# Row scores of 32 queries of four heads in one stationary block, with the query columns stored in block order

**Trace summary.** One profiled execution on the slowest core, in us unless ns is written; L12 is line 12 of the kernel. 1 busy time (PEld: TensorE's weight loads), 2 busy tenths in 40 slices (PEclk: granted clock), 3 DMA queues, 4 the chain that ended last, 5 costly groups with the idle time before them and its releaser, 6 DMA issues.

```text
span 332.7 us, 5087 instructions
## 1 busy us (share of the span) xinstructions
PE 322.1 (97%) x1909; PEld 154.2 (46%) x1909; DVE 223.9 (67%) x376; ACT 162.9 (49%) x284; POOL 102.0 (31%) x137
## 2 busy tenths in 40 slices
PE   7999999998999999899999999999999999999995
PEld 2545444444554455454445445544554454434441
DVE  4679974996455765886787677767876875752114
ACT  1536278767533333664456445544655464453420
POOL 4110003848444444332223222311332232222220
PEclk9999999999999999999999999999999999999999
DMA  7951000263100000010111011101101110000003
GB/s 252 385 213 34 32 32 33 84 186 110 34 0 3 0 0 4 0 48 6 49 50 40 13 49 51 32 20 49 49 21 33 49 44 8 34 4 32 34 33 126
DMA packets 16825, 18.94 MB, mean 57 GB/s; under 512 B 3969, under 2 KB 13185, under 8 KB 16801
## 3 DMA queue, kind: packets, MB, share of 16 engines
q1 hardware_dynamic: 15984, 18.06, 16.7%
q10 hardware_dynamic: 816, 0.56, 0.5%
HBM read 13.23 MB, written 5.37 MB: 56 GB/s over the span
## 4 chain that ended last, share of the span: by engine, by line
PE 79%; DVE 10%; issue 3%; ACT 2%; DMA 2%; SPq 2%; POOL 0%; POOLq 0%; DVEq 0%; ACTq 0%
PE ps L851 16%; PE ps L882 10%; PE ps L942 10%; PE ps L909 9%; PE ps L931 9%; PE ps L785 8%; PE ps L959 6%; DVE negm L685 5%; PE ps L905 4%; PE ps L791 2%; SPq L243 2%; DMA x_sb<-x 1%; DVE xnT L715 1%; PE ps L776 1%; PE ps L868 1%
## 5 line engine op out<-in xcount | busy, mean ns | idle before, releaser
L685 DVE TENSOR_REDUCE negm<-ps 128x4 f32<-128x1024 f32 (+2 forms) x96 | 98.9, 1041 | 23.8 <-PE ps L909 23.8
L851 PE MATMUL ps<-xhl,mgu 128*128 128x512 f16 (+1 forms) x352 | 78.9, 379 | 0.0
L503 ACT ACTIVATE mgu<-ps 128x512 f32<-128x512 f32 x80 | 47.3, 597 | 43.5 <-PE ps L931 42.1
L503 ACT ACTIVATE early<-ps 128x512 f32<-128x512 f32 x80 | 47.3, 597 | 42.6 <-PE ps L931 41.2
L931 PE MATMUL ps<-raw,kstack 98*128 98x512 bf16 x160 | 59.9, 381 | 0.1
L909 PE MATMUL ps<-kstack,raw 96*128 96x256 bf16 (+3 forms) x256 | 56.2, 299 | 0.0
L882 PE MATMUL ps<-mdT,hbuf 128*128 128x512 f16 (+1 forms) x176 | 52.5, 379 | 0.0
L851 PEld LDWEIGHTS ps<-xhl,mgu 128*128 128x128 f16 (+1 forms) x352 | 34.5, 99 | 38.5 <-issue 0.6
L905 PE MATMUL ps<-maskq,identb 128*128 128x128 bf16 (+2 forms) x176 | 42.9, 244 | 1.6 <-DVE negm L685 1.3
L344 POOL TENSOR_SCALAR_AFFINE_SELECT mgu<-mgu 128x512 f32<-128x512 f32 x32 | 20.3, 635 | 65.8 <-ACT mgu L503 65.6
L344 POOL TENSOR_SCALAR_AFFINE_SELECT early<-early 128x512 f32<-128x512 f32 x32 | 20.3, 634 | 64.9 <-ACT early L503 64.7
(11 more groups left out here) (92 smaller groups left out, 305.7 us busy)
## 6 DMA issues: line engine op xcount, KB each, us to landing
raw<-q_parts SPq DMA_DIRECT2D x96, 64.0 KB, 2.3
q_parts<-hbuf SPq DMA_DIRECT2D x8, 256.0 KB, 2.3
out<-x_sb SPq DMA_DIRECT2D x8, 256.0 KB, 2.0
early<-wqT SPq DMA_DIRECT2D x1, 1024.0 KB, 7.7
x_sb<-x SPq DMA_DIRECT2D x2, 512.0 KB, 12.2
wo_sb<-woT SPq DMA_DIRECT2D x1, 1024.0 KB, 16.0
q_parts<-hbuf SPq DMA_DIRECT2D x8, 128.0 KB, 1.7
raw<-wg SPq DMA_DIRECT2D x1, 680.0 KB, 9.3
```

Source lines behind the costliest of these rows:

```text
L503: nc.scalar.activation(dst, ps[:, 4 + s % 2, :].rearrange("p (h q) -> p h q", h=GH), ACT.Exp, scale=float(HD) ** -0.5).then_inc(exp_ready, 1)
L685: nc.vector.tensor_reduce(negm[:, g % 2, heads[0]:heads[-1] + 1, t], src, axis=AX.X, op=ALU.max, negate=True).then_inc(rows_used, 1)
L851: last = nc.tensor.matmul(ps[0:rows, bank, :], w[:, c, m * P:m * P + rows], xh[:, c, t], start=c == 0 and h == 0, stop=c == DC - 1 and h == 1)
```

**Starting point.**

| what | value |
|---|---|
| time, median of 3 | 334.32 us (334.25 to 334.7) |
| profiled execution: time, span | 334.44 us, 332.7 us |
| TensorE busy (matmul) | 322.1 us, 97% |
| TensorE weight load busy | 154.2 us, 46% |
| VectorE busy | 223.9 us, 67% |
| ScalarE busy | 162.9 us, 49% |
| granted TensorE clock | 1.0 of full speed |
| row score products, L909 | 256, 56.2 us busy |
| mask products, L905 | 176, 42.9 us busy |
| column score products, L931 | 160, 59.9 us busy |
| maxima on VectorE, L685 | 96, 98.9 us busy, 23.8 us idle before them, waiting for L909 |
| in that, TensorE idle before L905, waiting for L685 | 1.3 us |

**Reference program.**

```python
def attn(x):                                   # x: (2, 512, 512)
    q = (x @ wq_w.T + wq_b).reshape(b, t, 32, 16)
    k1 = x @ wk_w.T + wk_b                     # (b, t, 16), shared by all heads
    v1 = x @ wv_w.T + wv_b
    scores = einsum('bqhd,bkd->bhqk', q, k1) / sqrt(16)
    scores = where(causal, scores, -inf)
    attn = einsum('bhqk,bkd->bqhd', softmax(scores), v1)
    return attn.reshape(b, t, 512) @ wo_w.T + wo_b

def ffn(x):                                    # weights ternary, mixed by an 8x8x8 sign table
    h = silu(oct_ternary_linear(x, w_gate)) * oct_ternary_linear(x, w_up)
    return oct_ternary_linear(h, w_down)

xn = layernorm(x)
out = x + attn(xn) + ffn(xn)
```

**Change tried.** A stationary block of `scores_by_row` now holds 32 queries of all four heads of the group, 128 in all, so its products run over the keys up to the end of a 32 or 64 token block, not of a 128 token tile. There are 16 such products a group, for query block j (j = 0 to 15) over 64(j // 2 + 1) keys, 4,608 columns in all against 5,120. The masks are written by products with `pick`, which repeats 32 mask rows for the four heads: 12 a group, four of 128 columns, four of 64 and four of 32, against 11 with 2,048 columns.

The stack's columns have a new order: head, query within the block, block, with the block innermost. Row block j is therefore every 16th column of the stack (32 bytes apart), and the moving operand of `scores_by_column` is read as head, block, query, where neighbouring queries are 32 bytes apart. ScalarE, VectorE and GpSimd write or read the query parts in this order when they split them. The weights of the query projection and their bias are reordered on the host so that a group's rows are feature by head. The maxima come out of the reduction with the queries on the partitions and 16 blocks along the row, in the stack's order, and go to DRAM from there; the turn on TensorE and the copy out of PSUM are gone. The split of a group's maxima into two bf16 parts moves from the end of one step to just after the second unit of the next. The reductions are 8 a group in 6 units, where they were 6.

```diff
-UNITS = [(1, (0, 1, 2, 3), 2), (0, (0, 1, 2, 3), 4), (2, (0, 1), 1), (2, (2, 3), 1), (3, (0, 1), 1), (3, (2, 3), 1)]
+QB = 32
+QJ = T // QB
+UNITS = [((0, 0, 0), (1, 0, 4 * QB), (2, 1, 0)), ((3, 0, 0),), ((4, 0, 0),), ((5, 0, 0),), ((6, 0, 0),), ((7, 0, 0),)]
+ONE_BANK = 4
...
+        def by_block(tokens):
+            return tokens.rearrange("p (j q) -> p j q", j=QJ)
+
+        def in_order(columns):
+            return columns.rearrange("p (q j) -> p j q", j=QJ)
...
             def load_stack(g):
                 sp.wait_ge(q_out[g // 2], 32)
                 for r, (part, _) in enumerate(PAIRS):
-                    sp.dma_start(
-                        qstack[r * HD:(r + 1) * HD, (g % SLOTS) * GW:(g % SLOTS + 1) * GW].rearrange("d (h t) -> d h t", h=GH),
-                        q_dram[part, (g % GB) * GH * HD:(g % GB + 1) * GH * HD, (g // GB) * T:(g // GB + 1) * T]
-                        .rearrange("(h d) t -> d h t", d=HD)).then_inc(stack_ld[g % 2], 16)
+                    sp.dma_start(qstack[r * HD:(r + 1) * HD, (g % SLOTS) * GW:(g % SLOTS + 1) * GW],
+                                 q_dram[part, g // 2, g % 2 * GH * HD:(g % 2 + 1) * GH * HD]
+                                 .rearrange("(d h) t -> d (h t)", h=GH)).then_inc(stack_ld[g % 2], 16)
 
             def load_maxima(g):
-                sp.wait_ge(mt_read, g + 1)
-                sp.dma_start(m_dram[g], mrows[:, g % 2, :]).then_inc(mrow_st[g % 2], 16)
+                sp.wait_ge(mparts_ready, g + 1)
+                sp.dma_start(m_dram[g].rearrange("r p j -> p r j"), mparts[:, g % 2]).then_inc(mrow_st[g % 2], 16)
                 sp.wait_ge(mrow_st[g % 2], 16 * (g // 2 + 1))
                 sp.dma_start(qstack[BANDS:ROWS, (g % SLOTS) * GW:(g % SLOTS + 1) * GW],
-                             m_dram[g].rearrange("(r s) q -> r (s q)", r=2)).then_inc(mrow_ld[g % 2], 16)
+                             m_dram[g].rearrange("r p j -> r (p j)")).then_inc(mrow_ld[g % 2], 16)
 
             out_t = out.rearrange("(n p) d -> p n d", p=P)
 
...
-            for m in (identf, ident16, identb):
+            for m in (identf, ident16):
                 nc.gpsimd.affine_select(out=m[:], in_=m[:], compare_op=ALU.not_equal, fill=1.0, base=0,
                                         pattern=[[-1, P]], channel_multiplier=1).then_inc(consts, 1)
+            nc.gpsimd.affine_select(out=pick[:], in_=pick[:], compare_op=ALU.not_equal, fill=1.0, base=0,
+                                    pattern=[[0, GH], [-1, QB]], channel_multiplier=1).then_inc(consts, 1)
             nc.gpsimd.affine_select(out=maskq[:], in_=maskq[:], compare_op=ALU.is_ge, fill=MASKED, base=0,
-                                    pattern=[[-1, P]], channel_multiplier=1).then_inc(consts, 1)
+                                    pattern=[[QB, 2], [-1, 2 * QB]], channel_multiplier=1).then_inc(consts, 1)
...
             def q_first(u):
                 act.wait_ge(q_ready, u + 1)
-                nc.scalar.activation(qhigh[:, u, :], ps[:, Q_BANK + u % DC, :], ACT.Identity,
+                nc.scalar.activation(in_order(qhigh[:, u, :]), by_block(ps[:, Q_BANK + u % DC, :]), ACT.Identity,
                                      bias=bq_sb[:, u % DC:u % DC + 1]).then_inc(q1_ready, 1)
...
             def maxima(g, n):
-                t, heads, per = UNITS[n]
-                keys = (t + 1) * P
-                bank = 4 * (g < EARLY) + 2 * (n % 2)
-                banks = slice(bank, bank + len(heads) // per)
                 dve.wait_ge(rows_ready, NU * g + n + 1)
-                if t < 2:
-                    src = ps[:, banks, 0:per * keys].rearrange("p b (h k) -> p (b h) k", h=per)
-                else:
-                    src = ps[:, banks, 0:keys]
-                nc.vector.tensor_reduce(negm[:, g % 2, heads[0]:heads[-1] + 1, t], src, axis=AX.X, op=ALU.max,
-                                        negate=True).then_inc(rows_used, 1)
+                for a, at, col in UNITS[n]:
+                    bank, keys = 4 * (g < EARLY) + 2 * (n % 2) + at, 2 * QB * (a + 1)
+                    if a < ONE_BANK:
+                        src = ps[:, bank, col:col + 2 * keys].rearrange("p (j k) -> p j k", j=2)
+                    else:
+                        src = ps[:, bank:bank + 2, 0:keys]
+                    last = nc.vector.tensor_reduce(negm[:, g % 2, 2 * a:2 * a + 2], src, axis=AX.X, op=ALU.max, negate=True)
+                last.then_inc(rows_used, 1)
 
             def split_maxima(g):
                 dve.wait_ge(rows_used, NU * (g + 1))
                 if g >= 2:
-                    dve.wait_ge(mt_ready, g - 1)
-                flat = negm[:, g % 2].rearrange("p h t -> p (h t)")
+                    dve.wait_ge(mrow_st[g % 2], 16 * (g // 2))
+                flat = negm[:, g % 2]
                 nc.vector.tensor_copy(mparts[:, g % 2, 0, :], flat).then_inc(m1_ready, 1)
                 dve.wait_ge(m1_ready, g + 1)
                 nc.vector.tensor_tensor(mparts[:, g % 2, 1, :], flat, mparts[:, g % 2, 0, :],
                                         ALU.subtract).then_inc(mparts_ready, 1)
-
...
-            def copy_maxima(g):
...
-                if g >= 1 and n == 3:
-                    pe.wait_ge(mt_read, g)
-                t, heads, per = UNITS[n]
-                keys = (t + 1) * P
-                for at in range(len(heads) // per):
-                    bank = 4 * (g < EARLY) + 2 * (n % 2) + at
-                    diag = ps[:, bank, 0:per * keys].rearrange("p (h k) -> p h k", h=per)[:, :, keys - P:keys]
-                    nc.tensor.matmul(diag, identb[:], maskq[:].unsqueeze(1).to_broadcast([P, per, P]),
-                                     start=True, stop=False, skip_group_check=True)
-                    for a in range(per):
-                        at_q = (g % SLOTS) * GW + heads[at * per + a] * T + t * P
-                        last = nc.tensor.matmul(ps[:, bank, a * keys:(a + 1) * keys], qstack[0:BANDS, at_q:at_q + P],
-                                                kstack[0:BANDS, (g // GB) * T:(g // GB) * T + keys],
-                                                start=False, stop=a == per - 1, skip_group_check=True)
+                qs = (qstack[0:BANDS, (g % SLOTS) * GW:(g % SLOTS + 1) * GW]
+                      .rearrange("r (x j) -> r x j", j=QJ))
+                ks = kstack[0:BANDS, (g // GB) * T:(g // GB + 1) * T]
+                for a, at, col in UNITS[n]:
+                    bank, keys = 4 * (g < EARLY) + 2 * (n % 2) + at, 2 * QB * (a + 1)
+                    for odd in range(2):
+                        if a < ONE_BANK:
+                            if not odd:
+                                ends = ps[:, bank, col:col + 2 * keys].rearrange("p (j k) -> p j k", j=2)[:, :, keys - 2 * QB:keys]
+                                nc.tensor.matmul(ends, pick[:], maskq[:], start=col == 0, stop=False, skip_group_check=True)
+                            dst = ps[:, bank, col + odd * keys:col + (odd + 1) * keys]
+                        else:
+                            first = keys - (1 if odd else 2) * QB
+                            nc.tensor.matmul(ps[:, bank + odd, first:keys], pick[:], maskq[:, odd, 2 * QB - (keys - first):2 * QB],
+                                             start=True, stop=False, skip_group_check=True)
+                            dst = ps[:, bank + odd, 0:keys]
+                        j = 2 * a + odd
+                        last = nc.tensor.matmul(dst, qs[:, :, j], ks[:, 0:keys], start=False, stop=True, skip_group_check=True)
                 last.then_inc(rows_ready, 1)
-
...
             def scores_by_column(g, s):
...
-                qs = qstack[:, (g % SLOTS) * GW:(g % SLOTS + 1) * GW].rearrange("r (h q) -> r h q", h=GH)
-                nc.tensor.matmul(ps[:, 4 + s % 2, :].rearrange("p (h q) -> p h q", h=GH), kstack[:, at_k:at_k + P],
-                                 qs[:, :, t * P:(t + 1) * P], start=True, stop=True).then_inc(cols_ready, 1)
+                qs = (qstack[:, (g % SLOTS) * GW:(g % SLOTS + 1) * GW]
+                      .rearrange("r (x j) -> r x j", j=QJ)[:, :, t * TT:(t + 1) * TT])
+                nc.tensor.matmul(ps[:, 4 + s % 2, :].rearrange("p (h j q) -> p h j q", h=GH, j=TT), kstack[:, at_k:at_k + P],
+                                 qs.rearrange("r (h q) j -> r h j q", h=GH), start=True, stop=True).then_inc(cols_ready, 1)
...
-        "wqT": a["attn_wq_w"].T,
+        "wqT": a["attn_wq_w"].T.reshape(D, 2 * DC, GH, HD).transpose(0, 1, 3, 2).reshape(D, D),
```

More of the change, by code:

```diff
@@ L43 @@
 DIAG = [s for s, (kc, t) in enumerate(BLOCKS) if kc == t]
-UNITS = [(1, (0, 1, 2, 3), 2), (0, (0, 1, 2, 3), 4), (2, (0, 1), 1), (2, (2, 3), 1), (3, (0, 1), 1), (3, (2, 3), 1)]
+QB = 32
+QJ = T // QB
+UNITS = [((0, 0, 0), (1, 0, 4 * QB), (2, 1, 0)), ((3, 0, 0),), ((4, 0, 0),), ((5, 0, 0),), ((6, 0, 0),), ((7, 0, 0),)]
+ONE_BANK = 4
+SPLIT_AT = 1
 NU = len(UNITS)
@@ L53 @@
 ROWS_AT = {10 + NU * g + n: (g, n) for g in range(EARLY) for n in range(NU)}
```

(52 more changed lines are left out.)

**Outcome.** New time over old: 1.3909, so slower.

The changed kernel takes 466.0 us (463.37 to 472.19, 4 runs) against 334.34 us: a ratio of 1.3909, 95% interval 1.3847 to 1.3971. It is 132 us slower.

A forecast was written before the change was run, and what follows sets the result against it. TensorE was taken to set the pace in the scores stage: 334.3 - 9 (fewer columns) + 35 (spread column reads) + 7 (strided weights) is 367, put slightly lower at 364 us, range 323 to 376.

The forecast's parts named there:

- The premise: In the stage with the scores TensorE, busy 97% of the span, sets the pace, and VectorE waits for it.
- The strongest way to the other side: Spread reads stream at full rate, only the shortening is left: 326 us; any faster result had chance 0.37.
- the price of a spread column: Column products reading their moving operand 32 bytes apart gain 0.217 us each, 35 us in all.
- the shorter row part: Row scores and masks on TensorE: 1,664 fewer columns a group, 3.4 us before and 2.8 after, 9 us saved over 16 groups.
- the spread weights: Strided weights of the 256 row products, no longer hidden behind short masks, cost an estimated 0.03 us each, 7 us.
- the f32 products: TensorE products of 512 f32 columns, 0.441 us against 0.224 for 16-bit, taken as the charge for a spread read.
- The masks of 32 and 64 columns: Eight new masks can hardly cost less than the 0.06 us of a 128-column one, since each needs its own weights.
- short products: On TensorE short products are spaced 0.08 us, not 0.055, so not all of the 0.7 us a group comes.

The follow-up runs named there:

- the kernel with ten spacings: Changed kernel with a group's ten column products reading 512 columns each at ten different spacings into contiguous PSUM columns; 404.8 us in one execution.

**Why the kernel is slower, and why the prediction was wrong.**

The direction was forecast, the size was not: 364 us with a range to 376 against 466.0 measured. The premise held that TensorE sets the pace of the stage with the scores. The strongest way to the other side, 326 us if spread reads stream at full rate, is ruled out by the 0.90 us that a spread product takes.

**The main cause is the moving operand of the 160 column products, read 32 bytes from one column to the next.** With nothing else changed back, contiguous reads bring the time from 466.0 to 338.67 us. With even the same columns read, but in storage order, in runs of four neighbours, it is 365.9 us. Each product of 512 columns takes 0.90 us of TensorE instead of 0.22, 109 us in all.

**The failing step is the price of a spread column.** The sum was 334.3 less 9 for the shorter row part, plus 35 for the spread reads of the column products, plus 7 for the spread weights, 367 us. The prediction took the 35 from the f32 products, which take 0.441 us where 16-bit ones take 0.224, and charged 0.217 us a product, 35 us in all. That was a ratio of two for twice the bytes of contiguous data; nothing in the trace of before read columns apart, so it bounded nothing. The measured extra is 0.68 us, three times that. Products at ten spacings show its shape (duration of one): 379 ns at 2 bytes, 391 at 4, 614 at 8, 1,064 at 16, and about the same from there to 64. The f32 row was no measure for it.

**The clock was left out.** In the changed kernel's column stage the granted clock averaged 0.89, and 0.80 over its first 172 us, where it had been 1.0. It was at the low level of 1.2 GHz for part of the time, without TensorE having been idle in the stage: what it had been doing was stream spread columns and the products between them. The contiguous products around take 0.85 us a pair instead of 0.43 at that level, the spread ones 0.90 to 0.92 at either. The loss is what contiguous reads gave back beyond the 109 us: 127 - 109, about 18 us. All eight executions of the two kernels in which every column product is spread over 32 bytes had a granted clock of 0.90 to 0.93; no execution of any other had less than 0.978. But such reads do not always go with the low clock: in the changed kernel it was 1.00 over the last 126 us of the same stage, and in the kernel with ten spacings, where six of ten column products have 16 bytes or more between columns, it was 0.80 from 148 to 165 us and 1.00 from there on. So the low clock goes with the spread reads in these runs; what brings it on is open.

**The split of the queries was left out.** It stands ahead of the column stage, and its 16 steps on ScalarE write bf16 values 32 bytes apart: 2,455 ns where one took 687, 2,404 where one took 622. GpSimd's third step went from about 1,160 to 2,424 ns. The chain of work that ended last holds five of these steps of ScalarE, 11.9 us, in the changed kernel, where it held three, 1.8 us, before; and the first column product moved from 137.3 to 148.3 us. With contiguous column reads in both, a contiguous split took the kernel from 338.67 to 324.87 us, 14 us by the medians and 10 by the profiled spans, which had the same granted clock. The prediction read only TensorE's rows.

**The price of the spread weights was about right.** The estimate was 7 us; reading the weights of the row products contiguously instead took 324.87 to 319.55 us, 5.3 us. The weight load lasts 146 ns instead of 98, but most of it lies behind the product before.

**The gain of the shorter row part was put too low.** It was forecast at 9 us, weights apart; with nothing spread anywhere the kernel takes 319.55 us against 334.8 before, 15 us less, and 10 us less with the spread weights in it, where the sum had 2. Two steps of it failed. The masks of 32 and 64 columns were said to cost hardly less than the 0.06 us of one of 128, since each needs weights of its own. With contiguous weights they are spaced 0.03 us from the product that follows. Eight a group in 16 groups at 0.03 us less are about 4 us. And short products were said to be spaced 0.08 us and not 0.055, a misreading of the timeline: four products of 128 columns start at 193.59 us and the next instruction, which turned the maxima, at 193.91, but the four have a merged duration of 0.39 us where one has 0.218, so their starts are 0.057 apart and the rest belongs to the change to that next instruction. The new products of 64 and 128 columns, four a group, are spaced 0.03 and 0.057 us when everything is contiguous, which is about another 2 us over 16 groups.

**Put right, the sum closes.** 367 us, plus 74 for the price of the spread reads (109 for 35), about 18 for the clock and 10 to 14 for the split, less 8 for the row part (a gain of 10 for one of 2), is 461 to 465 us, against 466.0 measured.

The steps from end to end, by medians: 334.8 before; 319.6 with the shorter row part and everything contiguous; 324.9 with the spread weights; 338.7 with the spread split; 466.0 with the spread column reads. In these kernels the contiguous accesses take other queries or keys than the maxima need, and in part than the scores need, so they price the parts and are no replacements. The one kernel here that reads the very columns it should in a better order, in runs of four, takes 365.9 us, and is still 9% slower than before.

**What to carry to other kernels.**

Before an order of storage is chosen for one reader, list every engine that reads or writes the tile and give each its distance between neighbouring elements: here the order served 256 weight loads and taxed 160 moving reads and 24 writes of the split. Where the spread can't be avoided, put it on the weights (5 us here) and walk the moving operand so that a few neighbours come together, since runs of four 16-bit columns cost almost nothing. The order of the results in PSUM must then follow the same walk: writing them 128 bytes apart cost 27 us here. A price that no row of the profile shows deserves a range as wide as the ignorance (this one ended at 376 us): one product with the new access pattern would have told it.

**What the runs showed of the hardware.**

- A moving read of 16-bit columns on TensorE costs by the 16 bytes that it touches. Spaced 16 to 32 bytes, 512 columns take 0.88 to 0.90 us, up to 1.76 ns each, and 0.84 us at 64 bytes. If each 16-byte piece costs 1.76 ns, two columns in a piece (8 bytes apart) make 0.88 ns a column, 0.45 us, and 614 ns was measured against 379, 0.235 more, which fits; four in a piece make 0.44 ns a column, which is near the contiguous pace, and 391 and 397 ns were measured. This is a rule that fits the ten spacings, and no other test of it was made. The Trainium skill, "Advanced Engine Details and Errata", section SBUF Cachelines, says that SBUF has 16-byte cachelines and that at least two hits on a line are needed to absorb the latency. The line size agrees with where the cost goes flat. Two hits were not enough here: 8 bytes apart took 614 ns. Four hits gave nearly full pace; three were not measured.
- This read goes at the same pace at either clock of TensorE: 0.90 to 0.92 us beside contiguous pairs of 0.43 and of 0.85.
- Writing the results 128 bytes apart in PSUM raised a product's duration from 397 to 597 ns, and its distance to the next start from 0.23 to 0.39 us. The same page, section PSUM Cachelines, says that a non-contiguous pattern slows matmuls significantly; this trace agrees, at 0.3 ns a column.
- ScalarE paid more than TensorE for a spread of 32 bytes: 1.77 us for 512 bf16 values written, 3.5 ns each. VectorE's step of the split, which reads one bf16 operand so, went from about 750 to 1,136 ns.
- Weights 32 bytes apart load in 146 ns instead of 98, against 2.8 times the duration for the moving operand.
